# The second half's step sizes made in the second scan group instead of beside the FFN gates, in an eight-core state-space and FP4 feed-forward kernel

## The chip, the cores and the metric

The kernel runs on the 8 cores of one Trainium2 chip. Each core takes two of the sixteen sequences and all of the weights; the cores exchange nothing. The time is that of the slowest core in microseconds of device time, and a kernel's time is the median of its runs. The engines are named as in the profile: PE (matrix multiply; PEld is its weight load), DVE (vector), ACT (scalar and table functions), POOL (GpSimd), SP (the queue that issues DMAs).

## The reference

After a layer norm, the same rows go through a Mamba block and through an FP4-quantised feed-forward network, and both are added to the input. Cut to what matters here:

```python
x_in = silu(conv1d(x_part, conv_w) + conv_b)                 # 256 channels
dbc = x_in @ x_proj_w.T                                      # delta_in (256), B (16), C (16)
delta = softplus(delta_in @ dt_proj_w.T + dt_proj_b)         # "dt" below
h = exp(dt * A) * h + dt * B_t * x_in_t                      # a scan over time, for each of 16 states
y = sum_s(h * C) + D * x_in
mamba = (y * silu(z)) @ out_proj_w.T
h_ffn = silu(fp4_linear(x, w_gate)) * fp4_linear(x, w_up)    # FP4 in blocks of 16
out = x + mamba + fp4_linear(h_ffn, w_down)
```

## The kernel before, in words

Channels lie on the 128 partitions, so the 256 channels are two halves (half 0 and half 1); a core's 512 time steps lie along the free axis. For each half there are 16 states, taken in groups of four: eight groups, n = 0 to 7, of which n = 0 to 3 belong to half 0 and n = 4 to 7 to half 1. There is no scheduler. Every engine has its own program, written out by hand, in which it goes in order; semaphores tie the programs together.

For each of the four scans (j = 0 to 3) of a group n:

- ACT makes exp(dt * A) into one of two PSUM banks `dA_ps` (`expo(n, j)`, L331). It needs `dt` of the half, and it waits for the scan before last, which frees the bank.
- `dbx` = u * B, with u = dt * x_in, comes from DVE in the first group (`first_dbx`, L544) and from POOL in all later ones, two states to an instruction (`times_b`, L675). B is spread over the partitions by PE in the first group (`b_over_partitions`, L823, matmuls that use 32 of the 128 rows) and by DMAs into `b_rows` in the later ones.
- DVE runs the scan (`scan(n, j)`, L555).
- PE turns the states (`turn_states`, L709), ACT copies them out of PSUM (`move_turned`, L338; in group n it moves those of group n-1), and PE sums them with C (`sum_states`, L734).

`dt` of a half is made in two steps: PE multiplies into a PSUM bank (`delta(1, misc_ps[0])` for half 1, on L746), and ACT applies Softplus (`softplus_1`, L392). Exp, Softplus and Silu need three different tables of ACT; L390, L408 and L415 are explicit table loads. `u` of half 1 is one DVE product (L613), which POOL needs from group 4 on.

The feed-forward network is laid between the scans. Its gate and up weights, quantised on POOL (L236), are turned by PE (`turn_gate_up`, L810) and copied by ACT (L396). The quantised down weights and tokens are turned into `y_ps` (L817, L740) and copied (`move_down_xq`, L401, L404). Between groups 0 and 1 PE makes z (`z_proj`) and the products with gate and up (all on L746), ACT takes the Silus of z and of gate (`silus`, L411, L414), and DVE multiplies gate by up (`times_up`, L562). Each of these uses PSUM banks that an earlier step must have freed: z of half 0 goes to `misc_ps[0]`, where the product for `dt` of half 1 stood, and the third gate and up products follow in the same bank.

The hidden values are then quantised step by step between later scans: DVE takes the largest of each block in group 1 (`largest_hid`, L583) and the scale at its end (`small_scale`, L222), the reciprocal and its shrunk copy in group 2 (L223, L224). This last releases POOL's division (`by_rcp`, L226), behind which the rest of POOL's program stands.

Of the kernel before, what the change touches and what calls it, by code (L numbers as in the profile page):

```python
# [16 lines left out]
ALU = mybir.AluOpType  # L17
# [33 lines left out]
def mamba_ffn_program(nc, x, in_proj_w, conv_w, conv_b, x_proj_w, dt_proj_w, dt_proj_b, A_log, D,  # L51
# [11 lines left out]
    with ExitStack() as ctx:  # L63
# [13 lines left out]
        misc_ps = [bank(f"misc_ps{q}") for q in range(2)]  # L77
# [237 lines left out]
        def _(act):  # L315
# [18 lines left out]
            def move_turned(n, q):  # L334
                act.wait_ge(turned, 4 * n + q + 1)
                if q == 0 and n >= 2:
                    act.wait_ge(summed, n - 1)
                act.copy(hT[:, n % 2, 4 * q:4 * q + 4, :].rearrange("p o d -> p (o d)"),  # L338
                         turn_ps[q % 2][:, :]).then_inc(hT_moved, 1)
# [49 lines left out]
            def softplus_1():  # L389
                act.preload_act_table_set("softplus")  # L390
                act.wait_ge(made["delta"], 2)
                act.activation(dt[:, 1, :], misc_ps[0][:, :], ACT.Softplus, bias=dtb_col[:, 1:2]).then_inc(dt_done, 1)  # L392

            def move_gate_up(m):
                act.wait_ge(turned_ffn, m + 1)
# [32 lines left out]
            for n in range(STEPS):  # L428
                expo(n, 0)
                expo(n, 1)  # L430
                if n == 0:
                    move_gate_up(0)
                    move_gate_up(1)
                else:
                    move_turned(n - 1, 0)
                    move_turned(n - 1, 1)
                if n == 5:
                    move_yT(0)
                if n == 6:
                    move_hq(2)  # L440
                expo(n, 2)
                if n == 7:
                    move_turned(n - 1, 2)
                    move_turned(n - 1, 3)
                expo(n, 3)
                if n == 0:
                    softplus_1()
                    move_down_xq()
                    silus()
                elif n < 7:  # L450
                    move_turned(n - 1, 2)
                    move_turned(n - 1, 3)
                if n == 5:
                    move_hq(0)
                    move_hq(1)
# [4 lines left out]
        def _(dve):  # L460
# [126 lines left out]
            for n in range(STEPS):  # L587
                for j in range(SG):
# [6 lines left out]
                    if n == 1 and j % 2 == 1:  # L595
                        largest_hid(j // 2)
                    if n == 2 and j == 1:
                        dve.wait_ge(qh_v, 3)
                        small_rcp(dve, qh_scale).then_inc(qh_v, 1)
                        dve.wait_ge(qh_v, 4)  # L600
                        small_shrink(dve, qh_scale).then_inc(qh_v, 1)
# [7 lines left out]
                        dve.wait_ge(qh_v, 7)  # L609
                        step_off(dve, *H_[2:]).then_inc(qh_v, 1)  # L610
                if n == 0:
                    dve.wait_ge(dt_done, 2)
                    dve.tensor_tensor(u[:, 1, :], dt[:, 1, :], x_in[:, 1, :], ALU.mult).then_inc(u_done[1], 1)  # L613
                    for t in range(TILES):
                        times_up(t)
                if n == 1:
# [80 lines left out]
        def _(pe):  # L697
# [104 lines left out]
            def delta(e, ps):  # L802
                product(ps[:, :], [deltaT[:, k, e * P:e * P + P] for k in range(HALVES)],
                        [x_in[:, k, :] for k in range(HALVES)]).then_inc(made["delta"], 1)
# [19 lines left out]
                          start=True, stop=True).then_inc(b_made, 1)  # L824

            def z_proj(e):
                pe.wait_ge(*((dt_done, 2), (dbx_first, 2))[e])
                product(misc_ps[e][:, :], [inT[:, (1 + e) * P:(2 + e) * P]], [plain]).then_inc(made["z"], 1)

            pe.wait_ge(moved["bc"], 1)  # L830
            b_over_partitions(0)
            b_over_partitions(1)
            delta(1, misc_ps[0])
            turn_gate_up(0)
            turn_gate_up(1)
            b_over_partitions(2)
# [52 lines left out]
            for n in range(STEPS - 1):  # L889
# [19 lines left out]
                turn_states(n, 3)  # L909
                if n == 0:  # L910
                    start_y(0)
                if n == 3:
                    start_y(1)
                if n == 4:
# [40 lines left out]
```

## Time and profile before

| | |
|---|---|
| runs | 94.46, 95.37 and 95.00 us; median 95.0 |
| profiled execution | 94.41 us; its slowest core's span 92.6 us, so 1.8 us lie around the span |
| spans of the eight cores | 90.2 to 92.6 us |
| busy, core 4 | PE 71.5, DVE 71.5, POOL 60.3, ACT 59.6 us |

All views below are of this one execution. Times in them are microseconds from the start of that core's span. A row of the timeline has the start, the time from the start of its first to the end of its last instruction, the engine, the line, the operation, out<-in and how many; in brackets stands how long the engine had been idle before, and what ended that.

### The profile page before, as it was taken

The numbers are of one execution on the slowest core, as the hardware profiler recorded it, in microseconds if no ns is written. First come the engines' busy times: TensorE is split into PE (matmuls) and PEld (weight loads), VectorE is DVE, ScalarE is ACT, GpSimd is POOL, SyncE is SP. The second block draws the span as 40 slices with busy tenths as digits, with TensorE's granted clock in tenths as the row PEclk, the third lists the DMA queues.
The fourth block names the chain that finished last, engine by engine and source line by source line (L and its number), as shares of the span: only waits on it lengthen the run. The fifth ranks groups of instructions, "written<-read, shape, count | busy, mean of one in ns | idle before, by whom it ended". The sixth has DMA issues, their size and how long they took to land.

```text
span 92.6 us, 1520 instructions; the slowest of 8 cores (90.2 to 92.6 us)
## 1 busy us (share of the span) xinstructions
PE 71.5 (77%) x579; PEld 48.9 (53%) x579; DVE 71.5 (77%) x93; ACT 59.6 (64%) x105; POOL 60.3 (65%) x38
## 2 busy tenths in 40 slices
PE   3944999998799998983670099793876999599960
PEld 2213966421244454762650088682765898485950
DVE  0069548997795990899999999999999989785330
ACT  5012736979708999988716766978879996950000
POOL 6600044439799999903960999999399999990000
PEclk9999999999999999999999555999999999999998
DMA  0979920000138799899900000084000000000004
GB/s 18 282 184 236 415 85 0 0 0 0 28 140 310 162 345 159 156 249 396 347 28 0 0 7 0 19 262 172 7 0 0 0 0 7 0 0 0 0 0 113
DMA packets 6258, 9.56 MB, mean 103 GB/s; under 512 B 1510, under 2 KB 4556, under 8 KB 6124
## 3 DMA queue, kind: packets, MB, share of 16 engines
q1 hardware_dynamic: 5980, 9.22, 32.9%
q10 hardware_dynamic: 272, 0.26, 0.9%
q8 instruction: 4, 0.07, 0.3%
q14 instruction: 2, 0.02, 0.1%
HBM read 8.07 MB, written 1.41 MB: 102 GB/s over the span
## 4 chain that ended last, share of the span: by engine, by line
POOL 36%; PE 27%; issue 15%; DMA 7%; ACT 6%; DVE 4%; SPq 1%; POOLq 0%
POOL dbx L675 28%; DMA conv_col<-in_L_attn_conv_w 7%; POOL fp_quotients L236 5%; PE misc_ps L746 5%; PE y_ps L734 3%; PE misc_ps L869 3%; PE dA_ps L762 3%; PE turn_ps L709 3%; PE misc_ps L864 3%; ACT hT L338 2%; PE y_ps L882 2%; POOL fp_quotients L231 2%; DVE fp_quotients L231 2%; PE y_ps L740 1%; ACT L381 1%
## 5 line engine op out<-in xcount | busy, mean ns | idle before, releaser
L555 DVE TENSOR_TENSOR_SCAN hs<-dA_ps,dbx 128x512 f32<-128x512 f32 x32 | 37.0, 1205 | 1.5 <-ACT dA_ps L331 1.4
L675 POOL TENSOR_TENSOR dbx<-u,b_rows 128x1024 f32<-128x1024 f32 x14 | 35.4, 2557 | 3.7 <-DMA b_rows<-bc_rows_dram 3.7
L709 PE MATMUL turn_ps<-ident,hs 128*128 128x128 f32 x112 | 17.3, 301 | 11.2 <-DVE hs L555 10.6
L331 ACT ACTIVATE dA_ps<-dt,A_col 128x510 f32<-128x510 f32 x32 | 21.6, 694 | 6.1 <-DVE hs L555 6.1
L709 PEld LDWEIGHTS turn_ps<-ident,hs 128*128 128x128 f32 x112 | 14.6, 198 | 14.1 <-DVE hs L555 11.7
L338 ACT COPY hT<-turn_ps 128x512 f32<-128x512 f32 x28 | 15.1, 591 | 2.3 <-PE turn_ps L709 2.2
L734 PE MATMUL y_ps<-hT,c_diag 128*32 128x128 f32 x224 | 8.6, 300 | 0.9 <-ACT hT L338 0.9
L226 POOL TENSOR_TENSOR fp_quotients<-fp_values,ffn_scale 128x1120 f32<-128x1120 f32 x1 | 2.1, 2098 | 9.1 <-DVE ffn_scale L224 9.1
L734 PEld LDWEIGHTS y_ps<-hT,c_diag 128*32 128x32 f32 x224 | 6.6, 146 | 2.1 <-ACT hT L338 1.4
L752 PE MATMUL misc_ps<-ident 128*128 128x512 f32 x4 | 3.8, 1101 | 1.5 <-POOL ident L636 1.5
L226 POOL TENSOR_TENSOR fp_quotients<-fp_values,qh_scale 128x1408 f32<-128x1408 f32 x1 | 2.6, 2587 | 3.2 <-DVE qh_scale L224 3.2
L464 DVE BATCH_NORM_STATS2 stats<-x_sb 128x6 f32<-128x128 f32 x4 | 0.9, 280 | 4.9 <-DMA x_sb<-in_L_attn_x 4.9
L230 POOL TENSOR_TENSOR qx<-qx,qx_step 128x512 f32<-128x512 f32 x1 | 2.3, 2280 | 2.3 <-DVE qx_step L229 2.3
L236 POOL TENSOR_TENSOR fp_quotients<-fp_quotients,qh_scale 128x1408 f32<-128x1408 f32 x1 | 2.6, 2596 | 1.6 <-DVE fp_quotients L234 1.6
L746 PE MATMUL misc_ps<-xnT,convT 128*128 128x512 f32 x8 | 3.6, 592 | 0.0
L562 DVE TENSOR_TENSOR fp_values<-fp_values,misc_ps 128x352 f32<-128x352 f32 x3 | 1.6, 521 | 2.4 <-PE misc_ps L746 2.2
L762 PE MATMUL dA_ps<-dtwT,xp_nat 128*128 128x256 f32 x8 | 3.4, 571 | 0.0
L746 PE MATMUL misc_ps<-xnT,inT 128*128 128x512 f32 x6 | 3.3, 630 | 0.0
L864 PE MATMUL misc_ps<-downT,hqT 128*128 128x128 f32 (+1 forms) x24 | 3.1, 279 | 0.0
L343 ACT ACTIVATE rstd<-meanvar 128x4 f32<-128x4 f32 x1 | 0.2, 205 | 4.2 <-DVE meanvar L467 4.2
L864 PEld LDWEIGHTS misc_ps<-downT,hqT 128*128 128x128 f32 (+1 forms) x24 | 2.8, 191 | 0.2 <-issue 0.2
L236 POOL TENSOR_TENSOR fp_quotients<-fp_quotients,ffn_scale 128x384 f32<-128x384 f32 (+1 forms) x3 | 2.4, 821 | 0.6 <-DVE fp_quotients L231 0.5
(147 smaller groups left out, 134.0 us busy)
## 6 DMA issues: line engine op xcount, KB each, us to landing
b_rows<-bc_rows_dram SPq DMA_DIRECT2D x10, 512.0 KB, 5.7
c_diag_dram<-c_diag SPq DMA_DIRECT2D x1, 1024.0 KB, 5.8
c_diag<-c_diag_dram SPq DMA_DIRECT2D x2, 512.0 KB, 10.0
x_sb<-in_L_attn_x SPq DMA_DIRECT2D x1, 256.0 KB, 4.2
dtw_nat<-in_L_attn_dt_proj_w ACTq DMA_DIRECT2D x1, 256.0 KB, 4.0
xp_nat<-in_L_attn_x_proj_w SPq DMA_DIRECT2D x1, 256.0 KB, 5.4
in_nat<-in_L_attn_in_proj_w SPq DMA_DIRECT2D x1, 256.0 KB, 5.1
out<-x_sb SPq DMA_DIRECT2D x2, 128.0 KB, 2.1
```

The source lines that it names most:

```text
L226: by_rcp = lambda eng, sc, src, q: eng.tensor_tensor(blk(q), blk(src), wide(sc, 2), ALU.mult)
L236: by_scale = lambda eng, sc, q: eng.tensor_tensor(blk(q), blk(q), wide(sc, 1), ALU.mult)
L331: act.activation(cols(dA_ps[j % 2][:, :]), cols(dt[:, half, :]), ACT.Exp, scale=A_col[:, half, s:s + 1]).then_inc(exp_done, 1)
L338: act.copy(hT[:, n % 2, 4 * q:4 * q + 4, :].rearrange("p o d -> p (o d)"), turn_ps[q % 2][:, :]).then_inc(hT_moved, 1)
L555: dve.tensor_tensor_scan(out=hs[n % 3][:, TOK * j:TOK * j + TOK], data0=dA_ps[j % 2][:, :], data1=dbx[n % 3][:, j, :], initial=0.0, op0=AL ...
L675: pool.tensor_tensor(dbx[n % 3][:, 2 * p:2 * p + 2, :], u[:, half, :].unsqueeze(1).broadcast_to([P, 2, TOK]), b_rows[:, SG * sg + 2 * p:SG ...
L709: last = pe.transpose(turn_ps[q % 2][:, o * P:o * P + P], cols[:, 4 * q + o, :], ident[:, :])
L734: last = pe.matmul(y, lhsT=by_off(c_diag[:, sg, :])[:, off, :], rhs=hT[:, n % 2, off, :], start=False, stop=(n in (NSG - 1, STEPS - 2) and ...
L746: last = pe.matmul(ps, lhsT=l, rhs=r, start=(k == 0), stop=(k == len(lhs) - 1))
L752: pe.matmul(misc_ps[0][:, :], lhsT=ident[:, :], rhs=ident[:, :].unsqueeze(1).broadcast_to([P, TILES, P]), start=True, stop=True)
L762: return pe.matmul(dA_ps[0][:, DI * kb:DI * kb + DI], lhsT=xp_nat[:, c, kb * P:kb * P + P], rhs=dtwT[:, c, :], start=(c == 0), stop=(c == 1))
L864: pe.matmul(out_bank(t), lhsT=hqT[0:w, c, tok[t]], rhs=downT[0:w, c, :], start=(t % 2 == 0 and c == 0), stop=False, skip_group_check=True)
```

## The change

The product for `dt` of half 1 and its Softplus move from group 0 to the end of group 1, with a table load before and one after it; `u` of half 1 moves from the end of group 0 into group 2.

```diff
@@ ACT
                 act.preload_act_table_set("softplus")
                 act.wait_ge(made["delta"], 2)
                 act.activation(dt[:, 1, :], misc_ps[0][:, :], ACT.Softplus, bias=dtb_col[:, 1:2]).then_inc(dt_done, 1)
+                act.preload_act_table_set("natural_log_exp_and_others")
...
                 expo(n, 3)
                 if n == 0:
-                    softplus_1()
                     move_down_xq()
                     silus()
                 elif n < 7:
                     move_turned(n - 1, 2)
                     move_turned(n - 1, 3)
+                if n == 1:
+                    softplus_1()
@@ DVE
                     if n == 2 and j == 1:
+                        dve.wait_ge(dt_done, 2)
+                        dve.tensor_tensor(u[:, 1, :], dt[:, 1, :], x_in[:, 1, :], ALU.mult).then_inc(u_done[1], 1)
                         dve.wait_ge(qh_v, 3)
                         small_rcp(dve, qh_scale).then_inc(qh_v, 1)
...
                 if n == 0:
-                    dve.wait_ge(dt_done, 2)
-                    dve.tensor_tensor(u[:, 1, :], dt[:, 1, :], x_in[:, 1, :], ALU.mult).then_inc(u_done[1], 1)
                     for t in range(TILES):
                         times_up(t)
@@ PE
             def z_proj(e):
-                pe.wait_ge(*((dt_done, 2), (dbx_first, 2))[e])
+                pe.wait_ge(*((x_done, 2), (dbx_first, 2))[e])
...
             b_over_partitions(0)
             b_over_partitions(1)
-            delta(1, misc_ps[0])
             turn_gate_up(0)
             turn_gate_up(1)
...
                 if n == 0:
                     start_y(0)
+                    pe.wait_ge(hid_done, 3)
+                    delta(1, misc_ps[0])
```

On PE, between the spreading of the first two states of B and the turning of the weights, the kernel before has the product for `dt` of half 1 (out `misc_ps`, in `x_in` and `deltaT`):

```order
L823 MATMUL y_ps<-bc_rows,ident 128x512
L823 MATMUL misc_ps<-bc_rows,ident 128x512
L746 MATMUL misc_ps<-x_in,deltaT 128x512 x2
L810 MATMUL turn_ps<-ident,fp_quotients 128x128 x2
L810 MATMUL turn_ps<-ident,fp_quotients 128x96
L810 MATMUL turn_ps<-ident,fp_quotients 128x128 x2
L810 MATMUL turn_ps<-ident,fp_quotients 128x96
L823 MATMUL turn_ps<-bc_rows,ident 128x512 x2
```

The changed kernel has this on PE in the same place (its lines are numbered two higher):

```order
L825 MATMUL y_ps<-bc_rows,ident 128x512
L825 MATMUL misc_ps<-bc_rows,ident 128x512
L812 MATMUL turn_ps<-ident,fp_quotients 128x128 x2
L812 MATMUL turn_ps<-ident,fp_quotients 128x96
L812 MATMUL turn_ps<-ident,fp_quotients 128x128 x2
L812 MATMUL turn_ps<-ident,fp_quotients 128x96
L825 MATMUL turn_ps<-bc_rows,ident 128x512 x2
```

The product is gone from there; it stands behind the turned states of group 0 now.

On ACT, from the load that ends the Silus through group 1 (L331 the Exps, L338 the copies of the turned states), the kernel before has:

```order
L415 ACT_TABLE_LOAD
L331 ACTIVATE dA_ps<-dt,A_col 128x2x255 x2
L338 COPY hT<-turn_ps 128x512 x2
L331 ACTIVATE dA_ps<-dt,A_col 128x2x255 x2
L338 COPY hT<-turn_ps 128x512 x2
L331 ACTIVATE dA_ps<-dt,A_col 128x2x255 x2
```

And the changed kernel, on ACT in the same place:

```order
L416 ACT_TABLE_LOAD
L331 ACTIVATE dA_ps<-dt,A_col 128x2x255 x2
L338 COPY hT<-turn_ps 128x512 x2
L331 ACTIVATE dA_ps<-dt,A_col 128x2x255 x2
L338 COPY hT<-turn_ps 128x512 x2
L390 ACT_TABLE_LOAD
L392 ACTIVATE dt<-misc_ps,small_T 128x512
L393 ACT_TABLE_LOAD
L331 ACTIVATE dA_ps<-dt,A_col 128x2x255 x2
```

Two loads and the Softplus stand between group 1's last copy and group 2's first Exp; one load and the Softplus are gone from ahead of the copies L402 and L405, so that ACT has eight loads in place of seven. On DVE the product for `u` stands between group 2's second scan and the reciprocal.

## Rows read from the trace of the kernel before

**Rows 1.** Cores: span and mean granted clock of two of them.
```profile
core 4: 92.6 us, clock 0.959
...
core 7: 91.7 us, clock 0.926
```

**Rows 2.** Busy time by stretch, core 4: length, PE, PEld, DVE, ACT, POOL, clock, DMA.
```profile
39.40:83.00 43.60, 30.99 (x435) 26.36 (x434) 42.00 (x39) 33.99 (x60) 35.12 (x16) 0.92 0.23 79
```

**Rows 3.** DVE's timeline on core 4, from the end of group 0.
```profile
33.42 1.50 DVE L613 TENSOR_TENSOR u<-dt,x_in 128x512 f32<-128x512 f32 x1
37.14 0.52 DVE L562 TENSOR_TENSOR fp_values<-fp_values,misc_ps 128x352 f32<-128x352 f32 x1 [2.21 <-PE misc_ps L746]
...
39.35 2.33 DVE L555 TENSOR_TENSOR_SCAN hs<-dA_ps,dbx 128x512 f32<-128x512 f32 x2
...
45.52 2.43 DVE L222 TENSOR_SCALAR qh_scale<-qh_scale 128x88 f32<-128x88 f32 x1
47.87 2.32 DVE L555 TENSOR_TENSOR_SCAN hs<-dA_ps,dbx 128x512 f32<-128x512 f32 x2
```

**Rows 4.** DVE's timeline on core 7, and one row of core 3 (L613).
```profile
40.38 2.33 DVE L555 TENSOR_TENSOR_SCAN hs<-dA_ps,dbx 128x512 f32<-128x512 f32 x2
...
46.54 0.51 DVE L222 TENSOR_SCALAR qh_scale<-qh_scale 128x88 f32<-128x88 f32 x1
46.98 2.32 DVE L555 TENSOR_TENSOR_SCAN hs<-dA_ps,dbx 128x512 f32<-128x512 f32 x2
...
35.01 0.67 DVE L613 TENSOR_TENSOR u<-dt,x_in 128x512 f32<-128x512 f32 x1
```

**Rows 5.** POOL's timeline: two rows of core 4, then one of core 7.
```profile
43.17 4.72 POOL L675 TENSOR_TENSOR dbx<-u,b_rows 128x1024 f32<-128x1024 f32 x2 [3.70 <-DMA b_rows<-bc_rows_dram]
51.11 2.59 POOL L226 TENSOR_TENSOR fp_quotients<-fp_values,qh_scale 128x1408 f32<-128x1408 f32 x1 [3.22 <-DVE qh_scale L224]
...
50.21 2.59 POOL L226 TENSOR_TENSOR fp_quotients<-fp_values,qh_scale 128x1408 f32<-128x1408 f32 x1 [0.88 <-DVE qh_scale L224]
```

**Rows 6.** ACT's timeline on core 4.
```profile
30.26 1.28 ACT L390 ACT_TABLE_LOAD   x1
31.55 0.69 ACT L392 ACTIVATE dt<-misc_ps,small_T 128x512 f32<-128x512 f32 x1
32.14 0.58 ACT L401 COPY downT<-y_ps 128x128 f32<-128x128 f32 x3
...
42.35 1.06 ACT L338 COPY hT<-turn_ps 128x512 f32<-128x512 f32 x2
43.62 0.69 ACT L331 ACTIVATE dA_ps<-dt,A_col 128x510 f32<-128x510 f32 x1 [0.22 <-DVE hs L555]
```

**Rows 7.** PE's timeline on core 4 (a product counts two matmuls or more).
```profile
25.72 1.98 PE L746 MATMUL misc_ps<-x_in,deltaT 128*128 128x512 f32 x4
...
28.55 1.98 PE L823 MATMUL turn_ps<-bc_rows,ident 32*128 32x512 f32 x4
30.46 0.55 PE L817 MATMUL y_ps<-ident,fp_quotients 128*128 128x128 f32 x3
...
35.65 0.86 PE L746 MATMUL misc_ps<-gateT,xqT 128*128 128x352 f32 x2 [0.35 <-ACT silu_z L411]
...
44.76 1.17 PE L709 MATMUL turn_ps<-ident,hs 128*128 128x128 f32 x8 [2.32 <-DVE hs L555]
```

**Rows 8.** PE's timeline on core 0, the same product.
```profile
25.18 3.50 PE L746 MATMUL misc_ps<-x_in,deltaT 128*128 128x512 f32 x4
```

**Rows 9.** Busy time by stretch, core 0, columns as in rows 2.
```profile
25.00:27.00 2.00, 2.00 (x4) 0.86 (x4) 2.00 (x3) 0.00 (x0) 2.00 (x2) 0.63 0.48 147
27.00:29.00 2.00, 2.00 (x5) 0.86 (x5) 1.26 (x2) 0.00 (x0) 1.92 (x3) 0.52 0.97 266
```

**Rows 10.** Busy time by stretch, core 4, columns as in rows 2.
```profile
50.00:52.00 2.00, 0.00 (x0) 0.00 (x0) 1.97 (x4) 1.69 (x3) 0.89 (x1) 0.71 0.00 0
...
56.00:58.00 2.00, 2.00 (x30) 1.57 (x23) 2.00 (x3) 1.13 (x2) 2.00 (x2) 0.58 0.00 0
```

## The prediction

> **What bounds the kernel now.** I began with the cores, whose spans differ, so that each has to be followed by itself [rows 1]. Busy time by stretch shows who sets the pace: from 39.4 to 83.0 DVE works 42.0 of 43.6 us [rows 2], scans with the quantiser's steps between them. What delays DVE there delays the end; before that stretch, what delays its first scan does. Call S the start of the first scan of group 1: 39.35 on core 4 [rows 3], 40.38 on core 7 [rows 4]. The next mark is the start of POOL's division, which DVE's shrunk reciprocal releases: 51.11 on core 4, 50.21 on core 7 [rows 5]. From there to the end of the span it is 92.6 - 51.11 = 41.5 us and 91.7 - 50.21 = 41.5 [rows 1]: the same, although the two cores differ in clock. So the time is S, plus S to the division, plus 41.5, plus 1.8 around the span, and the change matters only through the first two.
>
> The cores differ between the marks because of L222, a small product in SBUF: 0.51 us on core 7 [rows 4], 2.43 on core 4 [rows 3], where it ends (47.95) as POOL's two products from 43.17 do (47.89) [rows 5]. DVE stands still behind POOL there, and how long hangs on when it arrives.
>
> **The change part by part.** *Out of group 0, on ACT.* A load (1.28) and the Softplus (0.69) go [rows 6]: 1.97 us. Not all of it is won. The next copy, at 32.14 now, needs PE's turned weights, which end at 30.46 + 0.55 = 31.0 [rows 7], so ACT starts 1.1 earlier at most. PE then has z and the gate products to do without a break, and its only waits in them are for ACT, the last of 0.35 ahead of the third gate product [rows 7]. The gain at S therefore lies between 0.35 and 1.1; I take 0.8, as a second, shorter wait ahead of z of half 0 goes too. DVE's own product for `u` (1.50 [rows 3]) costs nothing where it is: 2.21 us of waiting for PE follow it. If S comes earlier that wait is still over 1 us.
>
> *Into group 1, on ACT.* Load, Softplus and load, 1.28 + 0.69 + 1.28 = 3.25 us [rows 6] with the second load at the price of the first,, go between the copy that ends at 43.41 and the first Exp of group 2, at 43.62 [rows 6]. All later Exps queue behind them, and DVE's scans behind those. Worked in S of core 4: the copy ends at S + 4.06, the Exp starts at S + 7.35 and takes 0.69, the scan of group 2 can start at S + 8.05. It starts now at S + 6.60 on core 7 (46.98 - 40.38 [rows 4]) and at S + 8.52 on core 4 (47.87 - 39.35 [rows 3]). So the stall behind POOL covers the loads wholly on core 4 and mostly not on core 7. PE's product (1.98 [rows 7]) is needed at S + 5.3. It stands ahead of the turned states of group 1, for which PE waits 2.32 until 44.76 (S + 5.4) [rows 7], so it costs nothing as long as PE is fast. The two added waits, PE's for the third gate-by-up product and DVE's for `dt`, are over when they are reached: the one before S, the other when ACT's Softplus ends at S + 6.0, two scans before `u`.
>
> The Trainium skill, in "ScalarE: Activation LUTs", section "What ACT_TABLE_LOAD costs", counts 1.28 us of load and 1.38 of drain for each switch of tables. By that the two loads would take 2.8 us more, and the time below would be 100.4. The trace does not agree: the Softplus starts 0.01 us after its load ends [rows 6], so the sum goes by the rows.
>
> *Into group 2, on DVE.* The product for `u` stands between the second scan and the reciprocal. Beside POOL it took 1.50 us, alone 0.67 on core 3 [rows 3, 4]. POOL is idle there, so 0.6 net of the overlap of instructions that follow each other; 1.5 is the other bound. From the scan of group 2 to POOL's division it was 51.11 - 47.87 = 3.24; now 3.84. In all the division starts at S + 8.05 + 3.84 = S + 11.9.
>
> *The clock of PE.* The product that goes out of PE at 25.72 [rows 7] was nearly all of its full-width work there: around it stand matmuls for B on 32 rows of 128, and after it turned weights that wait for POOL. Without it PE does three transposes, half a microsecond, and then waits until about 28.0 for the second set. What such a gap does shows on core 0. There the granted clock was low, half its full value, from 25.5 to 28.9 (0.63 and 0.52 are the means of the two stretches [rows 9]), having fallen when the product had hardly begun; the product took 3.50 us [rows 8] where core 4, at full clock, took 1.98. In the changed kernel PE does less in this place than core 0 did before its clock fell, on every core. So I expect a low clock from 26 to 29 on, on all of them. It lasted 3.4 us on core 0. On core 4 it lasted 6.8 later in the program, from 50.8 to 57.7, worked out from the means 0.71 and 0.58 at its ends [rows 10]; there PE had begun with little to do, as it would here: what follows first is again B on 32 rows (1.98 [rows 7]), slower now.
>
> The price: from 28.55 to the third gate product at 35.65 PE works nearly without a break [rows 7], and S hangs on it. By rows 8, 1.98 becomes 3.50, so a microsecond of low clock gives 0.57 of work and loses 0.43 to 0.5. A low stretch of 3.4 us that begins at 27, in part over the wait to 28.0, loses 1.1; one of 6.8 loses 2.8; a third as long as the first makes it 4.5. Nothing covers this: DVE waits for the same products. I take 6.8, as on core 4, because the gap there is the nearest in kind. S then moves by 2.8 - 0.8 = +2.0.
>
> **The sum.** Core 7: S 40.38 + 2.0 = 42.4; division at 54.3; end of span at 95.8; time 97.6. Core 4: 39.35 + 2.0 + 11.9 + 41.5 + 1.8 = 96.5. The slowest counts: **97.6 us**, against 94.41 of the profiled execution and the median of 95.0, 0.6 above it. The three runs differ by 0.9, about 1%, which is as much as a measurement of this kernel can tell from no change.
>
> **The rivals.**
>
> *The clock stays high.* For it speaks that core 4 kept its clock through the same matmuls on 32 rows; against it, that core 4 had the product right behind them. S gains 0.8 and the loads cost what they cost: core 7 gets 39.6 + 11.9 + 41.5 + 1.8 = 94.8, no change. Chance 0.13.
>
> *One short low stretch,* as on core 0. S moves by 1.1 - 0.8 = +0.3: 95.9. What speaks for it is that core 0 recovered within 3.4 us; against it, that it recovered while doing the very product that is now gone. Chance 0.16.
>
> *Faster: the loads vanish in DVE's stall behind POOL.* Place: L222 and the first Exp of group 2. On core 4 the stall runs to S + 8.52, past the S + 8.05 at which ACT is ready, and an earlier S can bring L222 in before POOL's second product, which ends the stall altogether. With the clock high on all cores and the late cores being those that stood longest behind POOL, core 4's sum holds: 39.35 - 0.8 + 11.9 + 41.5 + 1.8 = 93.8. It decides from the point where L222 takes over 1.5 us on every late core; core 7 speaks against that. Chance 0.07.
>
> **How the numbers follow.** Two or more low stretches have 0.64, with 97.6 for two (0.44) and 97.6 + 1.7 = 99.3 for three (0.20). The range of the likeliest case alone, with its gain between 0.35 and 1.1 and `u` between 0.6 and 1.5, is 97.3 to 99.0. To hold 8 in 10 it has to take in three stretches at the top and the high clock at the bottom: 94.8 to 99.3. Slower by over 1% means above 95.95: all of the 0.64 and a little over half of the short stretch, 0.73. Faster by over 1%, below 94.05: 0.07. Between them 0.20.
>
> **What would show it.** Right, if in the changed kernel the granted clock is low over 28 to 33 on most cores, the B matmuls before group 0's third scan take nearly twice 1.98, and S lies near 42; if group 2's first scan starts about 8.05 after S, waiting for ACT with no wait for PE's product; if the division starts 11.9 after S and the end comes 41.5 after that. A clock at full value from 26 to 34 makes the largest term wrong, and the time then falls to about 95. If S to the division is well below 11.9, the loads found cover that I did not give them.

## The result and the profile after

The changed kernel takes 101.75 us (median of six runs, 100.74 to 102.78) against 95.0 for the kernel before in the same rounds: the ratio is 1.072, with a 95% interval of 1.066 to 1.078. The forecast was 97.6, with a range up to 99.3. Ratios leave out the runs in the slower state, in which the cores of a die stand at a lower clock; of these six runs two remain, and as all six have two or three pairs of cores at a mean clock of 0.79 to 0.82, the interval has that in it.

The first view is again the cores, of the profiled execution of the changed kernel (100.74 us). [Rows 1] had clocks of 0.93 and 0.96.

```profile
core 0: 98.7 us, clock 0.800
core 1: 99.0 us, clock 0.797
core 2: 98.6 us, clock 0.800
core 3: 97.7 us, clock 0.800
core 4: 97.8 us, clock 0.877
core 5: 95.8 us, clock 0.908
core 6: 96.9 us, clock 0.908
core 7: 96.8 us, clock 0.908
```

There are two things in it: seven of the eight cores are below their old clock (core 5 stands at 0.908 as before), and cores 0 to 3 are lower still. Busy time by stretch of core 1 (columns as in rows 2, the clock third from the end) shows two different low clocks at two different times. In the second row the clock is 1.00, and the 0.81 is the share of the DMA.

```profile
29.00:32.00 3.00, 3.00 (x4) 0.86 (x3) 0.69 (x1) 1.45 (x3) 2.95 (x3) 0.50 0.75 217
...
38.00:41.00 3.00, 3.00 (x11) 1.90 (x10) 0.88 (x2) 2.60 (x5) 0.95 (x1) 1.00 0.81 190
...
83.00:93.00 10.00, 9.05 (x77) 7.12 (x77) 4.39 (x6) 3.88 (x7) 3.92 (x3) 0.81 0.00 0
```

From 26.2 to 36.4 us the clock is at its lower level of the two, 1.2 of 2.4 GHz. All eight cores have such a stretch. It begins at 24.9 to 29.3 us and lasts 10.2 us on each. From 41.2 to 41.5 us on, cores 0 to 3 stand at 0.81, a value between the levels, apart from one half-clock stretch of 6.8 us that all cores have in group 2. Cores 4 to 7 do not have the 0.81.

TensorE's timeline of core 1 shows what stands before and in the first stretch; [rows 7] has the same place before.

```profile
25.30 0.52 PE L812 MATMUL turn_ps<-ident,fp_quotients 128*128 128x128 f32 x3
27.92 0.85 PE L812 MATMUL turn_ps<-ident,fp_quotients 128*128 128x128 f32 x3 [2.10 <-POOL fp_quotients L236]
28.70 3.78 PE L825 MATMUL turn_ps<-bc_rows,ident 32*128 32x512 f32 x4
32.40 0.90 PE L819 MATMUL y_ps<-ident,fp_quotients 128*128 128x128 f32 x3
33.10 1.06 PE L742 MATMUL y_ps<-ident,qx 128*128 128x128 f32 x4
```

Where the product stood there is now a wait of 2.10 us for POOL, and the B matmuls behind it take 3.78 us instead of 1.98 [rows 7]. VectorE pays for it. Ahead of its products with those B rows it waits 2.50 and 1.02 us (core 1, first two rows), where core 4 of the kernel before waited 0.94 and 0.17 (last two):

```profile
30.80 0.69 DVE L546 TENSOR_TENSOR dbx<-u,turn_ps 128x512 f32<-128x512 f32 x1 [2.50 <-PE turn_ps L825]
32.51 0.69 DVE L546 TENSOR_TENSOR dbx<-u,turn_ps 128x512 f32<-128x512 f32 x1 [1.02 <-PE turn_ps L825]
...
29.71 0.69 DVE L544 TENSOR_TENSOR dbx<-u,turn_ps 128x512 f32<-128x512 f32 x1 [0.94 <-PE turn_ps L823]
30.57 0.69 DVE L544 TENSOR_TENSOR dbx<-u,turn_ps 128x512 f32<-128x512 f32 x1 [0.17 <-PE turn_ps L823]
```

Its wait ahead of the gate-by-up products was 2.21 [rows 3] and is 4.60; 1.50 of that is `u`, which no longer stands there. The scan that begins group 1 (S) starts at 42.31 on this core, and at 41.3 to 44.6 on the eight.

```profile
40.05 0.52 DVE L564 TENSOR_TENSOR fp_values<-fp_values,misc_ps 128x352 f32<-128x352 f32 x1 [4.60 <-PE misc_ps L748]
...
42.31 2.33 DVE L557 TENSOR_TENSOR_SCAN hs<-dA_ps,dbx 128x512 f32<-128x512 f32 x2
...
48.47 0.21 DVE L222 TENSOR_SCALAR qh_scale<-qh_scale 128x88 f32<-128x88 f32 x1
50.71 2.34 DVE L557 TENSOR_TENSOR_SCAN hs<-dA_ps,dbx 128x512 f32<-128x512 f32 x2 [2.03 <-ACT dA_ps L331]
52.97 0.67 DVE L601 TENSOR_TENSOR u<-dt,x_in 128x512 f32<-128x512 f32 x1
```

L222 no longer stands behind POOL (0.21, before 2.43 and 0.51 [rows 3, 4]). VectorE waits 2.03 us for ScalarE instead, whose timeline on core 1 shows why:

```profile
46.38 1.28 ACT L390 ACT_TABLE_LOAD   x1
47.99 0.69 ACT L392 ACTIVATE dt<-misc_ps,small_T 128x512 f32<-128x512 f32 x1 [0.32 <-PE misc_ps L748]
48.69 1.28 ACT L393 ACT_TABLE_LOAD   x1
49.99 1.30 ACT L331 ACTIVATE dA_ps<-dt,A_col 128x510 f32<-128x510 f32 x2
```

The loads cost 1.28 us each and nothing around them. POOL's division starts at 54.56 on core 1; [rows 5] had 51.11.

```profile
54.56 2.59 POOL L226 TENSOR_TENSOR fp_quotients<-fp_values,qh_scale 128x1408 f32<-128x1408 f32 x1 [8.36 <-DVE qh_scale L224]
```

That is S + 12.25. On cores 4 to 7, where Softplus has no wait of 0.32 for TensorE's product, it is S + 11.94 or 11.95. From the division to the end of the span it is 44.4 us on core 1, 44.1 to 44.4 on cores 0 to 3, and 41.2 to 41.5 on cores 4 to 7, as before.

### The profile page after: what moved, and what is told of

Same layout as the page of the kernel before. It is cut to its first block, busy times and chain, and to the rows that moved or that the text cites. A ratio compares the mean times of both kernels' runs of the same rounds, so it can differ in the third digit from the quotient of the medians.

```text
span 99.0 us, 1521 instructions; the slowest of 8 cores (95.8 to 99.0 us)
## 1 busy us (share of the span) xinstructions
PE 79.7 (80%) x579; PEld 54.2 (55%) x579; DVE 68.8 (70%) x93; ACT 61.4 (62%) x106; POOL 59.9 (61%) x38
## 4 chain that ended last, share of the span: by engine, by line
POOL 34%; PE 29%; issue 17%; DMA 7%; ACT 5%; DVE 3%; SPq 1%; POOLq 0%
POOL dbx L677 26%; DMA conv_col<-in_L_attn_conv_w 7%; POOL fp_quotients L236 5%; PE misc_ps L748 4%; PE misc_ps L870 4%; PE y_ps L736 4%; PE misc_ps L865 3%; PE turn_ps L711 3%; PE dA_ps L764 3%; PE y_ps L883 2%; ACT hT L338 2%; POOL fp_quotients L231 2%; DVE fp_quotients L231 2%; DVE u L537 1%; ACT L381 1%
## 5 line engine op out<-in xcount | busy, mean ns | idle before, releaser
L677 POOL TENSOR_TENSOR dbx<-u,b_rows 128x1024 f32<-128x1024 f32 x14 | 34.9, 2525 | 2.6 <-DMA b_rows<-bc_rows_dram 2.5
L711 PE MATMUL turn_ps<-ident,hs 128*128 128x128 f32 x112 | 18.9, 323 | 8.0 <-DVE hs L557 6.0
L331 ACT ACTIVATE dA_ps<-dt,A_col 128x510 f32<-128x510 f32 x32 | 21.5, 693 | 3.2 <-DVE hs L557 3.1
L711 PEld LDWEIGHTS turn_ps<-ident,hs 128*128 128x128 f32 x112 | 15.6, 192 | 12.0 <-DVE hs L557 7.8
L338 ACT COPY hT<-turn_ps 128x512 f32<-128x512 f32 x28 | 15.2, 587 | 3.4 <-PE turn_ps L711 3.4
L736 PE MATMUL y_ps<-hT,c_diag 128*32 128x128 f32 x224 | 9.6, 325 | 0.8 <-ACT hT L338 0.8
L736 PEld LDWEIGHTS y_ps<-hT,c_diag 128*32 128x32 f32 x224 | 7.4, 145 | 2.3 <-ACT hT L338 1.4
L748 PE MATMUL misc_ps<-xnT,inT 128*128 128x512 f32 x6 | 4.1, 811 | 0.0
L546 DVE TENSOR_TENSOR dbx<-u,turn_ps 128x512 f32<-128x512 f32 x2 | 1.4, 689 | 3.5 <-PE turn_ps L825 3.5
L825 PE MATMUL turn_ps<-bc_rows,ident 32*128 32x512 f32 x4 | 3.8, 1096 | 0.0
L865 PE MATMUL misc_ps<-downT,hqT 128*128 128x128 f32 (+1 forms) x24 | 3.7, 312 | 0.0
L865 PEld LDWEIGHTS misc_ps<-downT,hqT 128*128 128x128 f32 (+1 forms) x24 | 3.4, 222 | 0.2 <-issue 0.2
```

Of the source, the lines that this page charges most:

```text
L331: act.activation(cols(dA_ps[j % 2][:, :]), cols(dt[:, half, :]), ACT.Exp, scale=A_col[:, half, s:s + 1]).then_inc(exp_done, 1)
L677: pool.tensor_tensor(dbx[n % 3][:, 2 * p:2 * p + 2, :], u[:, half, :].unsqueeze(1).broadcast_to([P, 2, TOK]), b_rows[:, SG * sg + 2 * p:SG ...
L711: last = pe.transpose(turn_ps[q % 2][:, o * P:o * P + P], cols[:, 4 * q + o, :], ident[:, :])
L736: last = pe.matmul(y, lhsT=by_off(c_diag[:, sg, :])[:, off, :], rhs=hT[:, n % 2, off, :], start=False, stop=(n in (NSG - 1, STEPS - 2) and ...
L748: last = pe.matmul(ps, lhsT=l, rhs=r, start=(k == 0), stop=(k == len(lhs) - 1))
L865: pe.matmul(out_bank(t), lhsT=hqT[0:w, c, tok[t]], rhs=downT[0:w, c, :], start=(t % 2 == 0 and c == 0), stop=False, skip_group_check=True)
```

## The experiments

The **clock theory**: without the product TensorE's clock falls on every core before group 1, and that is most of the loss. The **ACT theory**: the two table loads in group 1 (with `u` in group 2) are most of it. A third question came up at once, what the 0.81 belongs to. The table has all runs. S, the way from S to the division, and from there to the end are the lowest and highest of eight cores in the profiled execution. Before, S was 38.7 to 40.9, the way to the division 9.5 to 11.8, and to the end 41.2 to 41.5. Ratios are to the kernel before in the same rounds; for e8 and g1 none is on record.

| run | S | to division | to end | time, us | ratio, 95% |
|---|---|---|---|---|---|
| e1 product back | 38.3-39.9 | 11.9-12.4 | 41.2-41.6 | 95.32 | 1.010 (1.004-1.017) |
| e2 u alone | 39.4-41.7 | 10.1-12.2 | 41.2-41.5 | 95.48 | 1.005 (1.000-1.010) |
| e3 no loads | 41.6-43.4 | 10.8-10.9 | 41.2-41.5 | 97.64 | 1.033 (1.028-1.038) |
| e4 both | 37.8-39.8 | 10.8-12.0 | 41.2-41.5 | 94.66 | 1.001 (0.997-1.005) |
| e5 changed again | 42.0-43.4 | 11.9-12.3 | 41.2-44.5 | 101.67 | 1.070 (1.067-1.073) |
| e6 Exp and Ln, group 0 | 37.6-39.8 | 9.5-11.7 | 41.2-44.1 | 94.34 | 0.989 (0.985-0.993) |
| e7 Exp and Ln, group 1 | 37.6-39.5 | 10.9-11.9 | 41.2-44.4 | 97.14 | 1.026 (1.023-1.028) |
| e8 copies for loads | 42.2-43.5 | 13.0-13.1 | 44.1-44.4 | 102.35 | |
| e9 half product | 39.4-43.1 | 11.9-12.3 | 41.2-41.4 | 98.00 | 1.030 (1.024-1.036) |
| e10 product late | 44.2-47.0 | 11.9-12.0 | 41.2-41.4 | 101.17 | 1.060 (1.052-1.069) |
| e11 Exp and Ln, half 1 only | 38.7-40.2 | 9.6-11.8 | 41.2 | 94.46 | 0.993 (0.990-0.996) |
| f1 changed, same chip | 41.4-44.0 | 11.9-12.0 | 41.2-41.5 | 99.28 | 1.044 (1.038-1.051) |
| f2 no loads, same chip | 41.2-43.8 | 10.8-10.9 | 41.2-41.5 | 98.22 | 1.032 (1.025-1.038) |
| f3 copies, same chip | 42.2-44.4 | 12.4 | 41.2-41.5 | 99.82 | 1.051 (1.044-1.058) |
| f4 late, same chip | 44.2-46.2 | 11.9-12.0 | 41.2-41.5 | 101.62 | 1.067 (1.060-1.074) |
| g1 group 1 again | 38.6-39.5 | 10.9-12.6 | 41.2-41.6 | 96.90 | |
| g2 group 0 again | 38.6-39.9 | 10.0-11.7 | 41.2 | 96.42 | 0.984 (0.976-0.992) |

### The product and the loads, one at a time

e1 adds to the changed kernel:

```diff
             b_over_partitions(1)
+            product(misc_ps[0][:, :], [deltaT[:, k, P:2 * P] for k in range(HALVES)], [x_in[:, k, :] for k in range(HALVES)])
             turn_gate_up(0)
```

> The changed kernel, with a copy of the half-1 product (four 128x512 matmuls on all rows) left at its old place in TensorE's program; its result is not read, and the one that counts is still made in group 0. Clock theory (the changed kernel loses because without this product every core's TensorE falls to half clock at 25 to 29 us, and the clock of 0.81 on one die later follows from that): the granted clock stays at full from 25 to 41 us, the first scan of group 1 comes back from 41.3-44.6 to 39.5-40.5 us, the division stays 11.9 us behind it, and the time is about 95 us (94.3 to 97). Rival (the two table loads in group 1 and the u in group 2 carry the loss): the four extra matmuls cost nothing or their 2 us, and the time stays at 100 to 103 us.

It was 95.32: four matmuls whose result nobody reads take back nearly the whole loss. Not all of the difference to 101.75 is theirs, as e1 had no lasting 0.81; against the changed kernel without it (f1 below, 99.28, on another chip) it is 4.0 us. Core 7's TensorE, granted clock 1.00 over 29 to 32 us, has the B matmuls at their old 1.98:

```profile
27.14 1.98 PE L748 MATMUL misc_ps<-x_in,deltaT 128*128 128x512 f32 x4
28.96 1.01 PE L812 MATMUL turn_ps<-ident,fp_quotients 128*128 128x128 f32 x6
29.97 1.98 PE L825 MATMUL turn_ps<-bc_rows,ident 32*128 32x512 f32 x4
```

The copy fits into TensorE's wait for POOL, and S is no later than in the kernel before. Three cores (0 to 2) still had a half-clock stretch, of 3.4 us, as cores 0 and 3 had in the kernel before.

e3 takes the loads out of the changed kernel:

```diff
-                act.preload_act_table_set("softplus")
                 act.wait_ge(made["delta"], 2)
-                act.activation(dt[:, 1, :], misc_ps[0][:, :], ACT.Softplus, bias=dtb_col[:, 1:2]).then_inc(dt_done, 1)
-                act.preload_act_table_set("natural_log_exp_and_others")
+                act.activation(dt[:, 1, :], misc_ps[0][:, :], ACT.Exp, bias=dtb_col[:, 1:2]).then_inc(dt_exp, 1)
+                act.wait_ge(dt_exp, 1)
+                act.activation(dt[:, 1, :], dt[:, 1, :], ACT.Ln, bias=1.0).then_inc(dt_done, 1)
```

> The changed kernel, with half 1's Softplus written as Exp and then Ln with a bias of 1 in the table that is already loaded, so both table loads go from group 1 and one 0.69 us instruction comes: 1.38 us on ScalarE there instead of 3.25. Clock theory: the first scan of group 1 stays at 41.3 to 44.6 us and the half-clock stretch stays; the division moves from 11.9 to 10.2-10.8 us behind it; the time falls by 1.1 to 1.8 us to 100 to 100.6 us. Rival (loads carry the loss): back to 95 to 97 us.

S stayed late and the division came 1.1 us sooner, as the clock theory has it, but the time fell further than that, to 97.64, because the 0.81 was absent. The 1.1 us are less than what goes from ScalarE, two loads against an Ln of 0.63: the Exp now waits 0.96 to 0.98 us for TensorE's product, a wait that the first load had covered. Core 2:

```profile
48.47 0.69 ACT L392 ACTIVATE dt<-misc_ps,small_T 128x512 f32<-128x512 f32 x1 [0.96 <-PE misc_ps L749]
49.18 0.63 ACT L394 ACTIVATE dt<-dt 128x512 f32<-128x512 f32 x1
```

e4 is e1 and e3 in one.

> Both edits in one: the copy of the product at its old place and no table loads in group 1. If the two causes add up, the first scan of group 1 is at 39.5 to 40.5 us, the division 10.2 to 10.8 us behind it, and 41.4 + 1.8 us after it the time is about 93.5 us (92.9 to 95), under the 95.0 of the kernel before. If the loss has one cause alone, this run equals the better of the two single edits.

94.66, level with the kernel before, not under it. S came where it was expected. On four cores the division came 11.1 to 12.0 us behind it, because with S early L222 stands behind POOL again (1.2 to 2.1 us there). In e1 that stall and the wait for ScalarE lie beside each other, as on core 7:

```profile
45.95 1.98 DVE L222 TENSOR_SCALAR qh_scale<-qh_scale 128x88 f32<-128x88 f32 x1
47.88 2.34 DVE L557 TENSOR_TENSOR_SCAN hs<-dA_ps,dbx 128x512 f32<-128x512 f32 x2
...
43.18 4.69 POOL L677 TENSOR_TENSOR dbx<-u,b_rows 128x1024 f32<-128x1024 f32 x2 [1.37 <-DMA b_rows<-bc_rows_dram]
...
47.15 1.30 ACT L331 ACTIVATE dA_ps<-dt,A_col 128x510 f32<-128x510 f32 x2
```

POOL's two products end at 47.87 there, and the first of ScalarE's Exps (0.69 each) at 47.84. The scan starts 8.09 us after S (39.79), as in the changed kernel, where it waits for ScalarE alone. So the loads are worth 1.1 us where S is late, and 95.32 - 94.66 = 0.7 where it is early and the stall covers part of them (the intervals of these two runs just overlap).

### How much of the product, and where

e9 has one of the product's two parts at the old place, e10 the whole behind the B matmuls:

```diff
             b_over_partitions(1)
+            product(misc_ps[0][:, :], [deltaT[:, 0, P:2 * P]], [x_in[:, 0, :]])  # e9
             turn_gate_up(0)
...
             b_over_partitions(3)
+            product(misc_ps[0][:, :], [deltaT[:, k, P:2 * P] for k in range(HALVES)], [x_in[:, k, :] for k in range(HALVES)])  # e10
             turn_down()
```

> The changed kernel with half of the copy at the old place: one of the product's two parts, two matmuls of 128x512, 1.0 us of TensorE instead of 2.0; its result is not read. With none, every core's clock fell for 10.24 us and the time was 101.7; with the whole, the clock stayed up on most cores and the time was 95.3. If the clock theory holds and the loss goes by how long the clock is low, some cores keep the clock or have a shorter low stretch: the first scan of group 1 at 39.5 to 42 us, and 96 to 100 us. If any matmul in that gap will do, 95.3; if half is as good as none, 101 to 103.

98.0. One core, core 1, kept its clock (S 39.36); the others had low stretches of 3.4, 6.8 or 10.2 us. Within this one run S goes with the length: 39.4 without a stretch, 41.0 to 41.5 with 3.4 us, 42.1 with 6.8, 42.0 to 43.1 with 10.2. On core 1 TensorE's wait for POOL behind the half product is 0.88 us and the B matmuls take 1.98; on core 5 it is 1.12 and they take 3.78:

```profile
25.95 1.12 PE L748 MATMUL misc_ps<-x_in,deltaT 128*128 128x512 f32 x2
26.91 0.75 PE L812 MATMUL turn_ps<-ident,fp_quotients 128*128 128x128 f32 x3
28.78 0.85 PE L812 MATMUL turn_ps<-ident,fp_quotients 128*128 128x128 f32 x3 [1.12 <-POOL fp_quotients L236]
29.55 3.78 PE L825 MATMUL turn_ps<-bc_rows,ident 32*128 32x512 f32 x4
```

> The changed kernel with the whole copy of the product, not at its old place but behind the four B matmuls, ahead of the turn of the down weights; its result is not read. If the product keeps the clock only because it lies in TensorE's wait for GpSimd's gate weights at 26 to 29 us, the clock falls as in the changed kernel, the copy itself runs at half clock (3.8 us) on the path, and the first scan of group 1 is at 42.5 to 45.5 us, unless the clock returns one stretch sooner and pays for part of it: 100.5 to 104 us. If it only matters that TensorE does this work at all before the z products, the clock stays up or is back after one stretch, and the time is 95.5 to 98 us.

101.17: the same work in the wrong place is no use. All cores fell at 25.9 to 29.9 us for 10.2 us, S came at 44.2 to 47.0, in part later than expected, and the copy itself ran at half clock, on core 1:

```profile
30.23 0.85 PE L812 MATMUL turn_ps<-ident,fp_quotients 128*128 128x128 f32 x3 [1.78 <-POOL fp_quotients L236]
31.00 3.78 PE L825 MATMUL turn_ps<-bc_rows,ident 32*128 32x512 f32 x4
34.71 3.78 PE L748 MATMUL misc_ps<-x_in,deltaT 128*128 128x512 f32 x4
```

So the product keeps the clock because it lies in the wait for POOL's gate weights.

### u of half 1 alone

e2 moves only `u` in the kernel before:

```diff
                     if n == 2 and j == 1:
+                        dve.wait_ge(dt_done, 2)
+                        dve.tensor_tensor(u[:, 1, :], dt[:, 1, :], x_in[:, 1, :], ALU.mult).then_inc(u_done[1], 1)
...
                 if n == 0:
-                    dve.wait_ge(dt_done, 2)
-                    dve.tensor_tensor(u[:, 1, :], dt[:, 1, :], x_in[:, 1, :], ALU.mult).then_inc(u_done[1], 1)
```

> The kernel before, with only u of half 1 moved from the end of group 0 to the middle of group 2. By the forecast's term (c) the first scan of group 1 stays where it is, because VectorE waits there for TensorE's up product anyway, and the division comes 0.6 to 0.7 us later: 95.0 to 95.8 us against 95.0. Rival 1: nothing, because VectorE stands in group 2 behind GpSimd for 0.5 to 2.4 us and u only fills that: ratio 1.000. Rival 2: the u at 1.5 us in group 0, beside GpSimd, was on the path to the first scan of group 1, and its going brings a gain of up to 1 us.

The ratio of 1.005 (1.000 to 1.010) is 0.45 us, with an interval that touches zero: the prediction's term for `u` at 0.6 fits, and the gain of rival 2 is out (the median of S is 40.0, before 40.1). The profile settles rival 1 too: from group 2's first scan to the division it is 3.83 to 3.85 us on all eight cores, in the kernel before 3.23 or 3.24.

### The 0.81

e5 is the changed kernel without an edit.

> The changed kernel once more, unaltered, on the chip that ran the first four experiments. Its profile had a granted clock of 0.81 on one die from 41 us to the end, worth 2.9 us there, while the run without table loads, whose program is the same up to 46 us, had none of it. If 0.81 belongs to this program, it comes again: 101 to 103 us, with a mean clock of 0.79 to 0.82 on two or more cores in each run. If it belonged to the chip or the moment, the time is that of the run without loads (97.64 us) and the 1.1 us by which its division comes sooner: 98.4 to 99.0 us.

This run went to another chip than the first four, so it could not tell chip from program: 101.67, with 0.81 on two or three pairs of cores in each run. Beside it stood e8, which is e3 with copies behind the Ln:

```diff
                 act.activation(dt[:, 1, :], dt[:, 1, :], ACT.Ln, bias=1.0).then_inc(dt_done, 1)
+                for i in range(3):
+                    act.copy(spare[:, i, :], dt[:, 0, :])
```

> The run without table loads (97.64 us), with three copies of 0.59 us into a spare tile that nothing reads behind half 1's Ln, so that ScalarE is as long busy in group 1 as with the loads. If the loads cost their time on ScalarE and nothing else, the division is 11.7 to 12.1 us behind the first scan of group 1 and the time is 98.4 to 99.0 us, with no lasting 0.81. If an occupied ScalarE in group 1 is what brings the lasting 0.81, it is 101 to 103 us. If the time stays at 97.6, the wait for ScalarE is hidden and the loads cost more than their time.

102.35, with 0.81 on all eight cores of the profiled execution. The division came 13.0 to 13.1 us after S and not 11.7 to 12.1: the copies stand behind the Exp, so they do not cover its wait for TensorE's product as the first load did. It looked as if a busy ScalarE in group 1 brought the 0.81. But it begins at 41.9 to 43.5 us, ahead of group 1's edit, where e3, e5 and e8 are the same program. Hence four kernels on one chip: the changed one (f1), e3 (f2), e8 (f3) and e10 (f4), without further edits.

> The changed kernel, on one chip with the next three. If the busy ScalarE in group 1 brings the 0.81 to the end: 101 to 103 us here and with the copies, and none in the other two. If it goes by the chip: either all four have it on a good part of the pairs of cores (101 to 103 us here), or none has it, and the time here is 98.4 to 99.0 us.

> The run without table loads, on the same chip. If the busy ScalarE in group 1 brings the 0.81: none here, and 97.3 to 98.2 us as before. If it goes by the chip and this chip has it: 100 to 101.3 us, with mean clocks of 0.79 to 0.83 on pairs of cores.

> The run with three copies in place of the loads, on the same chip. Its division is 13.1 us behind the first scan of group 1, so without 0.81 it takes about 99.5 us, with it 102.3 us. It has the 0.81 if the busy ScalarE brings it or if the chip has it, and not if the chip has none.

> The run with the copy of the product late, on the same chip: it has both the low stretch and the loads in group 1, and had no 0.81 in three runs on another chip (101.17 us). If the loads in group 1 bring the 0.81, it should have it here as the changed kernel does: 103 to 105 us. If the chip decides, it has it if the others do. If it has none where the changed kernel has it, then it hangs on the way in which TensorE's work lies before group 1: 100.3 to 102 us.

f1 to f3 had no lasting 0.81 in any of nine runs (mean clocks 0.87 to 0.91): the changed kernel took **99.28**, a little over the 98.4 to 99.0 expected, without loads 98.22, with copies 99.82. f4 had it in one of four runs, on a whole die (104.95 there, 101.1 to 101.8 in the others). So the same program has the 0.81 in one measurement and not in another. These differ by the chip and by the moment, and no run tells the two apart. Nor does it take the missing product, as e1's expectation had it: e6 and e7 below have the product in its place, and the 0.81.

It need not last either. In e1 cores 0 and 1 had it for 3.5 us from 40 us on, in e4 cores 4 and 5 for 12.5 and 12.8 us, and both pairs were back at full clock for the tail; their way from the division to the end was 41.3 to 41.6 us.

What a lasting 0.81 takes shows in two places, the last two scans and the tail. Core 1 of the changed kernel in its first profile, at 0.81:

```profile
83.15 1.11 ACT L338 COPY hT<-turn_ps 128x512 f32<-128x512 f32 x2 [1.79 <-PE turn_ps L711]
...
84.89 1.22 DVE L557 TENSOR_TENSOR_SCAN hs<-dA_ps,dbx 128x512 f32<-128x512 f32 x1 [2.02 <-ACT dA_ps L331]
...
88.83 2.28 PE L883 MATMUL y_ps<-dbx,ident 128*128 128x512 f32 x4
...
92.54 2.31 PE L870 MATMUL misc_ps<-small_T,dbx 128*128 128x128 f32 x16
```

and core 3 in f1, at full clock:

```profile
83.24 1.08 ACT L338 COPY hT<-turn_ps 128x512 f32<-128x512 f32 x2 [0.51 <-PE turn_ps L711]
...
84.94 1.22 DVE L557 TENSOR_TENSOR_SCAN hs<-dA_ps,dbx 128x512 f32<-128x512 f32 x1 [0.71 <-ACT dA_ps L331]
...
88.44 1.88 PE L883 MATMUL y_ps<-dbx,ident 128*128 128x512 f32 x4
...
91.50 1.95 PE L870 MATMUL misc_ps<-small_T,dbx 128*128 128x128 f32 x16
```

The scan before the last waits for ScalarE, and ScalarE for the states that TensorE turns. So the last scan starts 31.9 us after the division on the cores at 0.81, and 30.6 on all others of these two profiles: 1.3 us. Behind it the end is a chain of TensorE products, 12.1 to 12.5 us long instead of 10.6 to 11.0, which is about 1.6 us more.

### A kernel that does better

If loads cost on ScalarE, they can go from the kernel before too. e11 writes half 1's Softplus in group 0 as e3 does in group 1. e6 does so for both halves and has `round_off` of the gate weights ahead of `u` of half 0; e7 is e4 with e6's edits for half 0, which the cut below shows; g1 and g2 are e7 and e6 once more.

```diff
-            act.preload_act_table_set("softplus")
+            act.preload_act_table_set("natural_log_exp_and_others")
             act.wait_ge(made["delta"], 1)
-            act.activation(dt[:, 0, :], y_ps[1][:, :], ACT.Softplus, bias=dtb_col[:, 0:1]).then_inc(dt_done, 1)
-            act.preload_act_table_set("natural_log_exp_and_others")
+            act.activation(dt[:, 0, :], y_ps[1][:, :], ACT.Exp, bias=dtb_col[:, 0:1]).then_inc(dt_exp, 1)
+            act.wait_ge(dt_exp, 1)
+            act.activation(dt[:, 0, :], dt[:, 0, :], ACT.Ln, bias=1.0).then_inc(dt_done, 1)
...
+            dve.wait_ge(qw_v, 7)
+            round_off(dve, *W_gate).then_inc(qw_v, 1)
             dve.wait_ge(dt_done, 1)
             dve.wait_ge(x_done, 2)
             dve.tensor_tensor(u[:, 0, :], dt[:, 0, :], x_in[:, 0, :], ALU.mult).then_inc(u_done[0], 1)
-            dve.wait_ge(qw_v, 7)
-            round_off(dve, *W_gate).then_inc(qw_v, 1)
```

> The kernel before, in its old order, with both Softplus written as Exp and Ln: one table load (natural log and exp) where there were two ahead of group 0, and no load between the Exps of group 0 and half 1's dt; round_off of the gate weights goes ahead of u of half 0 on VectorE, since dt of half 0 is 0.7 us later. If ScalarE's way from the Silus to the Silus sets the first scan of group 1, bc_rows is 0.6 us earlier and the second half of group 0 is 0.6 us shorter: the first scan of group 1 moves from 38.7-40.9 to 37.8-40 us and the time is 93.6 to 94.4 us against 94.7. Rival: TensorE waits for GpSimd's gate weights at 28 us whatever ScalarE does, and the time stays at 94.7.

> The run with both edits (94.66 us: half 1's dt in group 1 by Exp and Ln, the copy of the product at its old place), with half 0's Softplus as Exp and Ln too, and round_off ahead of u of half 0. If bc_rows 0.6 us earlier moves the first scan of group 0, everything after it is 0.5 us earlier: 94.0 to 94.3 us. Rival: the first scans of group 0 start no earlier, and the time stays at 94.7 us.

> The kernel before, in its old order, with only half 1's Softplus in group 0 written as Exp and Ln, so that the load of 1.28 us there goes and 0.69 us comes: ScalarE is 0.59 us shorter between the Exps of group 0 and the Silus. The run that did this for both halves gave 94.34 us (ratio 0.989). If half 1's load is on the path to the first scan of group 1, 94.2 to 94.5 us here; if the gain there came from half 0's earlier bc_rows, no change (94.7 to 95.0).

> The kernel with half 1's dt in group 1, all Softplus as Exp and Ln, and the copy of the product at its old place, on another chip. If its 97.14 us came from the chip's 0.81: the first scan of group 1 at 37.6 to 39.5 us, the division 10.9 to 11.8 us behind it as in its first profile, 41.4 us more to the end and 1.8 us around it: 93 to 94.3 us. If it came from the program, 96.5 to 97.5 us again.

> The kernel with half 1's dt in group 0 as before, and all Softplus as Exp and Ln, in the same rounds. Without 0.81 its runs took 93.5 to 94.3 us; the same is expected, a ratio of 0.985 to 0.993 to the kernel before. If the place of half 1's dt is worth nothing once loads and clock are out of it, both kernels of this call agree within 0.5 us.

e11 is a little faster than the kernel before: 94.46 against 94.95, ratio 0.993 (0.990 to 0.996), as expected if half 1's load is on the path, and two of its ten runs had a pair of cores at a mean clock of 0.83 to 0.86, as the pair with 0.81 has in e6's profile (0.82 and 0.86). e6 and g2 are the fastest where no pair fell so low (93.2 to 94.3 us, ratios 0.989 and 0.984), but they fell more often: a pair of cores or two in two of five and in five of seven runs, 96.1 to 97.2 us then, and the median of g2's runs is above that of the kernel before (94.83). So g2's expectation held for two runs of seven. e7 and g1 missed theirs: e7 had a pair or more that low in all six runs, g1 in three of five, while its other two took 94.11 and 94.66. Beside these, g2's two were 93.16 and 93.65, so group 0 looks like the better place for half 1's `dt` once clock and loads are out of it, from two runs each.

## Why the prediction missed

The sign was right, and so was the cause of the larger part of the loss; the size was not. Put together without the 0.81 (f1, medians of the eight cores of one profile): S went from 40.1 to 43.0, S to the division from 10.6 to 11.95; 2.9 + 1.3 = 4.2 us, and 99.28 - 95.09 is 4.2. The first measurement, with the 0.81, lies 2.5 above that.

- *Out of group 0, on ACT* (0.8 taken, 0.35 to 1.1): held. With the clock kept on five cores and low for 3.4 us on three (e1) the median of S is 39.1, which is 1.0 under the kernel before.
- *Into group 1, on ACT* (group 2's first scan at S + 8.05, no wait for the product): held, 8.09 on cores 4 to 7 and on all of f1; 8.4 on cores at 0.81, where Softplus waited 0.32 for the product.
- *What the Trainium skill counts for a switch of tables* ("ScalarE: Activation LUTs", "What ACT_TABLE_LOAD costs") was weighed as 2.8 us more and not taken. In the rows above the next Exp starts 0.02 us after its load ends and the second load 0.01 us after the Softplus, and two loads less made the division 1.1 us sooner, not more than the loads alone explain. No run here shows the drain.
- *Into group 2, on DVE* (0.6): held, `u` took 0.67 and the division came 3.85 after the scan, forecast 3.84.
- *The clock of PE*: right in mechanism, place and start, mis-sized. **This is the first step that failed**: "I take 6.8, as on core 4, because the gap there is the nearest in kind." It was 10.2 us on all cores. A third stretch had been priced (4.5 us of loss, 99.3) and given a chance of 0.20. Measured, f1 against e1, the median of S is 43.0 against 39.1, 3.9 us. That f1 took 99.28 is in part luck, as its slowest core starts S 1.0 us after the median. Likeness of the gap was a poor reason: every profile of a kernel with nothing put into this gap (the first, e3, e5, e8, e10, f1 to f4) has 10.2 us on each of its eight cores, e10 and f4 with a copy of the product in the middle of it. What sets the length stays open.
- *Division to end 41.5, "the same, although the two cores differ in clock"*: **the second step that failed**. It holds for cores that differ by how often they stand at half clock in groups 1 and 2 (41.2 to 41.6 in all runs), because VectorE sets the pace there [rows 2]. It does not hold for a clock that is low at the end: 44.1 to 44.5 at 0.81, 1.3 of it ahead of the last scan and 1.6 behind. Two cores at full clock at the end could not show that. Nothing in the rows of the kernel before had 0.81, and I gave it no chance.
- *The rivals*: the clock stayed high on no core, and the stall behind POOL covered nothing, as S was late. It came back with the early S of e1 and e4.

## What to carry to other kernels

A product that fills an engine's wait can be worth more than its own time: taken out of the wait for POOL, 2 us of matmuls cost 3.9 us, since the next 10.2 us, which are on the path to the scans, then ran at half clock. Before moving TensorE work, look at what is left in the gap and which products behind it are on the path. A table load is best removed, not moved: where Exp and Ln share a table, as here, Softplus can be both, for an Ln of 0.63 us more and 1.28 us less for each load. What the time gains depends on what else the load had covered: here a wait of 0.97 us for TensorE.

## What the runs showed of the chip

The clock of 0.81 was the surprise. It fell on neighbouring cores together (0 and 1, 2 and 3, and so on), for instance on one pair of e6, here with the two cores beside it:

```profile
core 0: 91.7 us, clock 0.862
core 1: 95.5 us, clock 0.819
core 2: 90.5 us, clock 0.943
core 3: 88.3 us, clock 0.961
```

By the mean clocks, it fell on 25 of 44 such pairs in the two measurements of the changed kernel that had it, and in f1 on none of 12, while e6's kernel had it on f1's chip in five of seven runs (g2). The kernel before had it for long in none of the 52 runs beside the experiments, whose mean clocks are 0.886 or more; one of the six beside the first measurement took 97.20 us, without clocks on record. So the program has a part, and so has the chip or the moment. What sets it off stays open; the runs tell its price alone, 2.9 us from the division to the end and 0.3 ahead of it in the changed kernel, where Softplus waits for TensorE.

The Trainium skill, in "TensorE: Matmul & The Clock Gate", section "Seeing it yourself", tells of a peak-current limit that takes a whole die to 13/16 of the clock once a third core of it runs dense matmuls, and holds it while the load lasts. The value agrees (0.81). A whole die has it in the first profile and, by its mean clocks, in one run of f4. Elsewhere the traces differ from what the Trainium skill states: in e6 one pair fell while the other two cores of the die, with the same work, never stood at 0.81.
